# A four-layer graph network: products with transposed h wait for its low part half by half

### Which function is being tuned?

```python
x: (64, 256, 512) f32; adj: (64, 256, 256) f32      # 64 graphs, 256 nodes, 512 features
# every layer: h = max(layernorm(x), 0); x = x + layer(h, adj)
# layer 0 (attention)
Wh = h @ W
e = leaky_relu(Wh @ a[:512] + swap(Wh @ a[512:]), 0.2)
attention = softmax(where(adj > 0.5, e, -9e15), axis=1)
out = elu(attention @ Wh)
# layer 1
Ah = adj + eye; dh = rsqrt(sum(Ah, -1))
out = relu((dh[:, :, None] * Ah * dh[:, None, :]) @ h @ kernel + bias)
# layer 2
out = relu((adj @ h) @ kernel) * row_mask
# layer 3
agg = (adj @ h) / max(sum(adj, -1), 1e-6)
out = relu(concat([h, agg], axis=2) @ W.T)
```

### Which lines change?

`project_first` no longer waits for both halves of ht_lo before its first product. `h_times` waits in front of each half of its sum, for as many halves as that part of the sum reads. `h_times` is called twice by `project_first` and twice by `gather_last`, so each graph has eight waits on `ht_lo_ready` in place of one. The order of the matmuls is the same.

```diff
             def h_times(k, psum, n, w):
                 c = slice(n * P, n * P + P)
-                return product(psum, [(ht_hi[:, f, c], ht_lo[:, f, c], w_hi[:, w, f], w_lo[:, w, f]) for f in range(FT)])
+                for half in range(2):
+                    wait(pe, ht_lo_ready, k.part(L3, NT, half))
+                    last = product(psum, [(ht_hi[:, f, c], ht_lo[:, f, c], w_hi[:, w, f], w_lo[:, w, f])
+                                          for f in range(HALF * half, HALF * half + HALF)], start=half == 0, stop=half == 1)
+                return last
 
             def project_first(k):
                 if k.g == 0:
                     wait(pe, w_lo_ready, 2 * WEIGHT_ORDER.index(4) + 2)
-                wait(pe, ht_lo_ready, k.done(L3, NT))
                 for n in range(NT):
                     t_free(k, n)
                     h_times(k, flat(T[:, HALF * n:HALF * n + HALF]), n, 4).then_inc(t_ready, 1)
```

### What does the profiler show before the change?

The page is one execution under the profiler, slowest core; times in us unless marked ns, Lnnn a source line. Parts: engine busy times, 40 slices in busy tenths (PEclk is TensorE's granted clock), DMA queues, the critical chain, the costliest instruction groups (busy, mean ns, idle before and its releaser), DMA issues.

```text
span 2555.8 us, 40394 instructions
## 1 busy us (share of the span) xinstructions
PE 2482.3 (97%) x13094; PEld 2135.8 (84%) x13094; DVE 2021.0 (79%) x4373; ACT 1397.8 (55%) x2571; POOL 1224.1 (48%) x1607
## 2 busy tenths in 40 slices
PE   2799999999999999999999999999999999999998
PEld 2688888888888888888888888888888888888887
DVE  6788878888888888788888888888788878878853
ACT  3565555555555555555556555555555555555542
POOL 2545545544544544544544545445445455455431
PEclk8899999999999999999999999999999999999999
DMA  4112222222222222221221222222222222222210
GB/s 144 44 42 57 55 66 54 57 67 52 59 67 51 60 66 51 60 67 49 62 66 50 62 59 56 63 58 57 61 59 57 60 61 56 60 61 56 49 34 25
DMA packets 355889, 149.40 MB, mean 58 GB/s; under 512 B 279520, under 2 KB 320096, under 8 KB 355680
## 3 DMA queue, kind: packets, MB, share of 16 engines
q1 hardware_dynamic: 355680, 146.82, 22.8%
HBM read 81.13 MB, written 33.62 MB: 45 GB/s over the span
## 4 chain that ended last, share of the span: by engine, by line
PE 95%; DVE 1%; issue 1%; POOL 1%; ACT 1%; SPq 0%; DMA 0%; POOLq 0%; ACTq 0%; DVEq 0%
PE O L340 46%; PE T L340 35%; PE X L340 13%; POOL h_lo L832 0%; SPq L287 0%; ACT h L466 0%; DMA act_out<-w_all 0%; POOL xs L797 0%; DVE ht_lo L684 0%; DVE p_lo L663 0%; DVE scores L590 0%; DVE w_lo L580 0%; DVE ln_stats L608 0%; POOL ln_scale L818 0%; DVE t_lo L669 0%
## 5 line engine op out<-in xcount | busy, mean ns | idle before, releaser
L832 POOL TENSOR_TENSOR h_lo<-h,h_hi 128x512 fp32r<-128x512 f32 x384 | 541.0, 1430 | 356.5 <-ACT h_hi L472 356.5
L466 ACT ACTIVATE h<-xs,ln_bias,ln_scale 128x512 f32<-128x512 f32 x512 | 395.7, 810 | 436.7 <-POOL ln_bias L826 436.7
L340 PE MATMUL O<-w_hi,t_hi 128*128 128x512 f32 x1536 | 597.9, 389 | 0.0
L340 PE MATMUL O<-w_lo,t_hi 128*128 128x512 f32 x1536 | 597.7, 389 | 0.0
L340 PE MATMUL O<-w_hi,t_lo 128*128 128x512 f32 x1536 | 597.7, 389 | 0.0
L669 DVE TENSOR_TENSOR t_lo<-T,t_hi 128x512 fp32r<-128x512 f32 x512 | 347.0, 688 | 251.7 <-ACT t_hi L478 251.5
L478 ACT CAST t_hi<-T 128x512 fp32r<-128x512 f32 x512 | 297.3, 582 | 409.1 <-PE T L340 409.1
L797 POOL TENSOR_TENSOR xs<-xs,act_out 128x512 f32<-128x512 f32 x128 | 164.7, 1310 | 584.1 <-ACT act_out L505 549.0
L608 DVE BATCH_NORM_STATS2 ln_stats<-xs 128x6 f32<-128x512 f32 x512 | 329.1, 680 | 23.7 <-POOL xs L803 16.9
L340 PEld LDWEIGHTS O<-w_hi,t_lo 128*128 128x128 f32 x1536 | 288.3, 188 | 59.9
L340 PEld LDWEIGHTS O<-w_hi,t_hi 128*128 128x128 f32 x1536 | 288.4, 188 | 55.3 <-DVE t_lo L669 0.5
(11 more groups left out here) (96 smaller groups left out, 5045.1 us busy)
## 6 DMA issues: line engine op xcount, KB each, us to landing
xs<-x SPq DMA_DIRECT2D x64, 512.0 KB, 5.2
out<-xs SPq DMA_DIRECT2D x64, 512.0 KB, 3.5
h<-act_out SPq DMA_DIRECT2D x976, 32.0 KB, 1.9
a_raw<-adj_t SPq DMA_DIRECT2D x64, 256.0 KB, 2.7
a_rows<-adj SPq DMA_DIRECT2D x64, 256.0 KB, 2.7
wh_rows<-wh_dram SPq DMA_DIRECT2D x61, 128.0 KB, 4.3
xs<-w_all SPq DMA_DIRECT2D x6, 512.0 KB, 7.2
act_out<-w_all SPq DMA_DIRECT2D x2, 512.0 KB, 6.6
```

Source lines behind the costliest of these rows:

```text
L340: last = nc.tensor.matmul(psum, s, m, start=(start and n == 0 and i == 0), stop=(stop and n == len(pairs) - 1 and i == 2))
L466: nc.scalar.activation(h[:, k.odd, m], xs[:, k.xb, m], ACT.Relu, bias=ln_bias[:, k.quad, m:m + 1], scale=ln_scale[:, k.quad, m:m + 1], acc ...
L832: nc.gpsimd.tensor_tensor(h_lo[:, k.odd, m], h[:, k.odd, m], h_hi[:, k.odd, m].bitcast(F32), ALU.subtract).then_inc(h_lo_ready, 1)
```

### How fast was the old version?

| | |
|---|---|
| time, median of 3 runs | 2560.43 us (2557.01 to 2562.32) |
| profiled execution | 2557.61 us, span 2555.8 us |
| PE busy | 2482.3 us (97%) |
| PEld busy | 2135.8 us (84%) |
| DVE busy | 2021.0 us (79%) |
| ACT busy | 1397.8 us (55%) |
| POOL busy | 1224.1 us (48%) |
| granted TensorE clock, mean | 0.993 |
| chain that ended last | PE 95%, DVE 1%, issue 1%, POOL 1%, ACT 1% |

### What happened to the run time?

Change in run time: -0.24%.

The changed kernel took 2553.24 us (median of 19 runs, 2550.16 to 2555.82) against 2560.14 us for the kernel before (19 runs, 2557.01 to 2562.63): ratio 0.9976, 95% interval 0.9969 to 0.9982, which is 4.6 to 7.9 us less. The prediction was 2553.7 us in 2549.5 to 2557.5.

The account below looks back on a forecast made before the run. TensorE, busy 97% of the span, was taken to bound the kernel. Steady-graph stalls (4.9 us) and the ends (1.9 us) sum to 6.8 us less: 2553.7 us, range 2549.5 to 2557.5.

Parts of the forecast that it names:

- the stall in the steady graphs goes: Ahead of the first T product, the weight load's wait for the second ht_lo half goes: 58 x 0.085 = 4.9 us.
- a smaller gain: X products of the same weights, waiting for nothing, also start 0.23 to 0.24 us apart: 0.06 us per graph, 3.5 us overall.
- the ends bring 1.9 us: At both ends, where h isn't carried, TensorE idles; the second half's 0.6 us comes off about three times, 1.9 us.
- the added waits are free: The seven added waits per graph are already satisfied and cost nothing, as the last T to first O step keeps 0.225 us.
- The 33 us: Each satisfied wait holds back the weight load as an open one does, over 64 graphs: 2593 us; chance of slower 0.05.
- VectorE won't slide into a new stall: VectorE's ht_lo follows from TensorE's own T result of the step before, so no new stall arises.

### Why was the prediction right, and which of its terms were off?

**Main cause.** TensorE sets this kernel's time (97% busy), and before each graph's 24 products with transposed h it waited for the second half of ht_lo, which the first 12 don't read. Waiting by half lets them start while VectorE still writes that half. With the whole wait put back in the changed kernel, and all the new waits kept, the time was that of the kernel before: 2560.28 us, ratio 1.0006. With the whole wait left alone and ht_lo made about 2.4 us ahead of use, 4.7 us went as well (2553.81 us). With the second half made later under the whole wait, so that the weight load waited 0.92 us in place of 0.23 us, each graph took 0.68 us longer and the kernel 2612.38 us.

**That the stall in the steady graphs goes: right, its size too small.** The step took 0.085 us for each of 58 graphs, 4.9 us, from the one long distance between the first two T products (0.31 us in place of 0.225 us). Measured over 20 graphs it was 0.105 us, 6.0 us for 57 graphs. The first distance makes 0.08 us of that on average (0.304 us in place of 0.227 us), and the rest lay in the next few products, which came 0.23 to 0.24 us apart behind the stall: the mean distance inside those 24 products was 0.2313 us before and is 0.2267 us now. The prediction kept a smaller gain open (0.06 us per graph), since in one graph, at 1236.99 us, the other products with transposed h, which don't wait for it, start unevenly too. That graph is an exception: over 55 steady graphs those products are 0.227 us apart from the first on, before and after the change.

**That the ends bring 1.9 us: too much for this trace.** The step took 0.6 us, a half of ht_lo, off three waits. The last two gave 0.52 and 0.54 us. The third is not a graph where TensorE transposes h, as the prediction had it, but the last one whose turned h comes by DMA. There ScalarE waited 5.44 us for the DMA in place of 4.72 us, and 0.31 us of the lead was lost. With only the two needed waits per graph it was 4.70 us, and this graph gained 0.52 us like the others. The first graph's products came 0.99 us earlier, but only 0.11 us of that was left three graphs on: TensorE then waited 0.40 and 0.21 us for t_lo, the low part of an earlier result in T, at 193 and 232 us. Two more short delays ahead of the same products (of p_hi with h_hi), at 540 and 2078 us, took about 0.4 and 0.5 us. With all this the products of the last graph came 5.98 us earlier. The too small term (4.9 us, measured 6.0 us) and the too large one (1.9 us, measured 0.9 us) nearly cancelled. That, and a measured gain which is itself only known as 4.6 to 7.9 us, is why 2553.7 us came so close to 2553.24 us; that closeness is luck.

**That the added waits are free: so in the steady graphs, open at the end.** With only the two needed waits per graph the kernel took 2550.77 us, ratio 0.9971 (0.9959 to 0.9982), which can't be told from 0.9976, and 20 steady graphs took 768.78 us, no less than 768.58 us. At the end the wait for the last DMA was 5.4 to 5.8 us in the profiles of the three kernels with eight waits and 4.7 us in the five others; whether the waits cause that is not shown. The 33 us that the prediction priced for met waits holding back the weight load did not come: a wait that is met leaves the load where it was, beside the running matmul (it starts at 1182.24 us, the matmul ahead of it at 1182.23 us). The Trainium skill, "TensorE: Matmul & The Clock Gate", section "Step-by-step: what each phase is for", says that the engine pulls a weight load ahead of matmuls still in flight, and this trace agrees: what the late half spoilt was that overlap. With the old wait the load was 0.23 us late, and 0.105 us of it reached the period.

**That VectorE won't slide into a new stall: right, but its reason was incomplete.** The prediction had ht_lo follow TensorE's own T result of the step before. It does, by way of ScalarE, whose t_hi waits for T (0.71 us) and whose ht_hi comes behind it, and VectorE idles 0.44 us for ht_hi. The prediction left out GpSimd's h_lo, which runs beside ht_lo and decides when it ends: in one graph ht_lo started 0.38 us later than usual and still ended 0.54 us after h_lo, as in the others. 0.68 us more work ahead of ht_lo on VectorE mostly filled the idle 0.44 us, moved the start of ht_lo by 0.08 us and left the time where it was (2559.93 us, ratio 1.0001). The changed kernel with the same extra work took 2555.03 us, ratio 0.9983.

### What carries over to other kernels?

Where the engine that sets the time waits for a tile in parts, wait for the part that the next instruction reads: here the added waits, met already, showed no cost in the steady graphs, and a 0.1 us hiccup per graph was 6.0 us, 0.23% of the time. Look at the wait of the weight load and not only of the matmul, because a load 0.23 us late showed as one longer matmul and no idle time on PE. Count such a hiccup over a whole period and not by its one visible gap, and expect the lead to be kept only where no DMA or other engine sets the pace. Read a distance that the forecast rests on in several graphs, as the one first read may be the exception.

### What did the runs show of the hardware?

- VectorE and GpSimd slowed each other. ht_lo (two operands in SBUF) took 0.69 us by itself and 1.37 and 1.77 us beside GpSimd's h_lo, whose two parts took 2.98 us together; apart, they took 1.29 us for both halves of ht_lo and 2.60 us for h_lo. A row sum with one operand kept its 0.68 us beside h_lo, and ht_lo with its first operand in PSUM took 1.28 us for both halves at 143 us, while h_lo ran. Beside h_lo, ht_lo ended 0.54 to 0.57 us after it, whether it had started 0.46 or 0.85 us after it. The Trainium skill, "GPSIMD Engine Reference", section "Specifications", has the two engines share their way to SBUF, with contention for VectorE instructions of two SBUF inputs; these rows agree.
- After a late weight load the next matmuls came 0.23 to 0.24 us apart for a while, in place of 0.227 us, which added 0.03 us per graph to the 0.08 us of the first gap.
- In the changed kernel's profile the granted clock was 0.54 from 2531.20 to 2534.90 us, in the last graph, after 1.99 us of idle TensorE, and this cost 1.6 us. The same idle time at the same place left it at 1.00 in the kernel with only the two needed waits, and so did 2.50 us in the kernel before. What decides between them stays open.
